# A block-sparse linear layer with a gated low-rank branch on eight cores: block-sum products moved behind later outputs, and 48 small extra matmuls in the first tiles

**Profiler page.** One profiled execution on the slowest core, in us unless ns is written; L12 is line 12 of the kernel. 1 busy time (PEld: TensorE's weight loads), 2 busy tenths in 40 slices (PEclk: granted clock), 3 DMA queues, 4 the chain that ended last, 5 costly groups with the idle time before them and its releaser, 6 DMA issues.

```text
span 1148.2 us, 14608 instructions; the slowest of 8 cores (1141.5 to 1148.2 us)
## 1 busy us (share of the span) xinstructions
PE 1073.6 (94%) x4928; PEld 485.0 (42%) x4928; DVE 657.6 (57%) x781; ACT 111.3 (10%) x196; POOL 95.6 (8%) x115
## 2 busy tenths in 40 slices
PE   0688999969599999999999999999999999999998
PEld 0233444424244444444444444444444444444443
DVE  2368778776666666665656565656565655444111
ACT  4367752000000000000000000000000000000000
POOL 2246771000000000000000000000000000000000
PEclk9979999989799999999999999999999999999999
DMA  9999777999999999999999999999999999776210
GB/s 237 243 329 295 244 226 215 306 278 316 313 326 313 321 322 315 320 320 316 299 301 294 292 295 297 294 296 296 300 296 292 295 297 297 222 222 186 74 45 37
DMA packets 104618, 309.43 MB, mean 269 GB/s; under 512 B 12000, under 2 KB 13152, under 8 KB 104544
## 3 DMA queue, kind: packets, MB, share of 16 engines
q1 hardware_dynamic: 64944, 235.01, 67.6%
q10 hardware_dynamic: 37008, 67.19, 17.4%
q0 software_dynamic: 2592, 6.29, 3.5%
HBM read 281.18 MB, written 33.55 MB: 274 GB/s over the span
## 4 chain that ended last, share of the span: by engine, by line
PE 84%; DMA 9%; DVE 2%; issue 2%; POOL 1%; ACT 1%; SPq 0%; DVEq 0%; ACTq 0%; POOLq 0%
PE PS L761 73%; PE PS L709 6%; DMA STG<-wf 3%; PE PS L727 2%; PE PS L775 2%; DMA STG<-xs 1%; DMA XN<-xs 1%; DMA WR<-wqk 1%; DMA STG<-wa 1%; DMA STG<-mask 1%; POOL R L366 1%; DVE XN L546 1%; DVE MS L571 0%; ACT R L440 0%; DVE WR L603 0%
## 5 line engine op out<-in xcount | busy, mean ns | idle before, releaser
L761 PE MATMUL PS<-XN,WR 128*128 128x512 bf16 x4096 | 908.7, 380 | 0.0
L761 PEld LDWEIGHTS PS<-XN,WR 128*128 128x128 bf16 x4096 | 401.7, 98 | 483.9 <-issue 5.1
L587 DVE TENSOR_TENSOR STG<-STG,BME 128x1024 f32<-128x1024 f32 x127 | 154.8, 1219 | 48.0 <-DMA STG<-wa 46.9
L603 DVE TENSOR_TENSOR WR<-STG 128x1024 bf16<-128x1024 f32 x126 | 154.3, 1225 | 37.7 <-DMA STG<-wf 28.3
L571 DVE TENSOR_REDUCE MS<-STG 128x32 bf16<-128x1024 int32 (+1 forms) x122 | 145.9, 1199 | 17.4 <-DMA STG<-mask 16.1
L620 DVE SCALAR_TENSOR_TENSOR R<-PS,BIAS,R 128x512 f32<-128x512 f32 x70 | 52.4, 749 | 166.7 <-PE PS L775 166.7
L709 PE MATMUL PS<-WR,XN 128*128 128x512 bf16 x512 | 125.9, 404 | 16.2 <-DVE XN L546 14.6
L620 DVE SCALAR_TENSOR_TENSOR XR<-PS,BIAS,XR 128x512 f32<-128x512 f32 x58 | 43.4, 749 | 137.4 <-PE PS L775 137.4
L709 PEld LDWEIGHTS PS<-WR,XN 128*128 128x128 bf16 x512 | 52.2, 105 | 82.2 <-issue 32.0
L381 POOL DMA_DIRECT2D R<-BmT x8 | 4.3, 538 | 736.0 <-PE PS L775 705.6
L546 DVE STREAM_TRANSPOSE XN<-R 128x512 f32<-128x512 f32 x64 | 40.7, 684 | 15.8 <-POOL R L366 8.5
(11 more groups left out here) (64 smaller groups left out, 232.6 us busy)
## 6 DMA issues: line engine op xcount, KB each, us to landing
STG<-wa SPq DMA_DIRECT2D x127, 512.0 KB, 6.5
STG<-wf SPq DMA_DIRECT2D x126, 512.0 KB, 7.6
STG<-mask SPq DMA_DIRECT2D x122, 512.0 KB, 7.0
R<-xr ACTq DMA_DIRECT2D x70, 256.0 KB, 6.8
out<-R ACTq DMA_DIRECT2D x70, 256.0 KB, 5.0
XN<-xs SPq DMA_DIRECT2D x32, 512.0 KB, 15.0
XR<-xr ACTq DMA_DIRECT2D x58, 256.0 KB, 6.6
out<-XR ACTq DMA_DIRECT2D x58, 256.0 KB, 5.1
```

Source lines behind the costliest of these rows:

```text
L587: v.tensor_tensor(w4, w4, bass.AP(blk_on.tensor, blk_on.offset, [list(blk_on.ap[0]), [1, 32], [0, 32]]), op=ALU.mult).then_inc(S["v_mul"], 1)
L603: v.tensor_tensor(WR.ap()[:, (u % RING) * 1024:(u % RING + 1) * 1024], stage(("w", u)), stage(("W", u)), op=ALU.add)\
L761: mm = t.matmul(out_bank(j).rearrange("p (t k) -> p t k", t=4), WR.ap()[:, at:at + 128], xn[:, 4 * g:4 * g + 4, 8 * v + b, :], start=(v == ...
```

**Timings so far.**

- time before, median of 3 runs: 1148.79 us (1147.73 to 1318.24)
- the profiled execution: 1149.78 us, its slowest core's span 1148.2 us
- spans of the eight cores: 1141.5 to 1148.2 us, granted clock 0.980 to 0.982
- TensorE busy: 1073.6 us (94%)
- VectorE busy: 657.6 us (57%)
- chain that ended last, by engine: TensorE 84%, DMA 9%, VectorE 2%, issue 2%
- TensorE in 230 to 258 us: busy 17.49 of 28, clock 0.87, DMA share 0.90
- TensorE in 287 to 316 us: busy 16.93 of 29, clock 0.76, DMA share 0.99
- TensorE in 316 to 1000 us: busy throughout, clock 1.00, DMA share 0.97 to 1.01
- TensorE in 57 to 86 us: busy 25.25 of 29, clock 0.78, DMA share 0.99
- idle of TensorE where the small matmuls go, in order: 3.29, 3.19, 3.47 and 3.16 us
- its matmuls behind these idle times: 8 in 2.52, 16 in 6.38, 4 in 1.86 and (after one join) 36 in 9.85, 24 in 6.90 us

**Task.**

```python
xn = _layernorm(x)                                   # x: (8, 2048, 4096), one batch element a core

# sparse branch: the mask switches 32x32 blocks of the weight on or off
bm = mask.reshape(Nb, 32, Kb, 32).sum(axis=(1, 3)) > 0
w = (weight.reshape(Nb, 32, Kb, 32) * bm[:, None, :, None]).reshape(N, K)
attn = einsum('bsk,nk->bsn', xn, w) + bias

# dense branch, with a gated low-rank term (E=8, DK=32, R=16)
q = einsum('bsi,ni->bsn', xn, Wq); k = einsum('bsi,ni->bsn', xn, Wk)
gate = softmax(einsum('bsed,bsed->bse', q, k) / sqrt(32))
h = einsum('bsi,eri->bser', xn, A)
ffn = einsum('bsi,oi->bso', xn, W) + b + einsum('bse,bser,eor->bso', gate, h, Bm)

out = x + attn + ffn
```

**Change tried.**

`blocks(2)` moves from behind output 5 to behind output 8, `blocks(3)` from behind 10 to behind 15. The later ones, which were behind 17, 23, 31, 39 and so on to 103, move to behind 21, 29, 37, 45 and so on to 109. `blocks(0)` and `blocks(1)` stay. On VectorE nothing is reordered. Twelve 256-column bf16 matmuls on the constant matrix `qm_sb` are put ahead of pieces (tile 0, piece 7), (2, 0), (3, 0) and (4, 7); they write PSUM bank 5, which nothing uses until `gen_h` starts it anew, and nobody waits for them.

```diff
+WARM_BEFORE = {(0, 7): 12, (2, 0): 12, (3, 0): 12, (4, 7): 12}
...
 def blocks_behind(j):
 
-    for h in range(2, NHALF):
-        summed = next(u for u in range(NU) if masks_by(u) >= 8 * h + 8)
-        at = next(step for step in range(NU) if mixed_by(step) > summed) + 2
-        assert at <= next(step for step in range(NU) if mixed_by(step) > 8 * h)
-        if at == j:
-            return h
-    return None
+    h = {8: 2, 15: 3}.get(j, (j + 11) // 8 if j > 15 and j % 8 == 5 else NHALF)
+    return h if h < NHALF else None
...
+    warm_sb = qm_sb.ap().bitcast(BF16)
...
+            def warm(n):
+
+                for _ in range(n):
+                    t.matmul(bank(5)[:, 0:256], warm_sb[:, 0:128], warm_sb, start=True, stop=True)
+
...
                 for piece in range(first, end):
+                    warm(WARM_BEFORE.get((ti, piece), 0))
                     for r in JOINED_BEFORE.get((ti, piece), ()):
                         join_stats(r)
                     gen(ti, piece)
```

**Effect.** The edit saved 2.2% of the run time.

The kernel with the change takes 1122.38 us (median of 4 runs, 1121.88 to 1122.63), against 1148.26 us before (4 runs). The ratio is 0.9777, 95% interval 0.9758 to 0.9796: 25.9 us or 2.2% faster. This slowest core is core 6 (before it was core 1), and all eight now lie between 1118.0 and 1120.9 us.

The account below looks back on a forecast made before the run. TensorE was taken to bound the kernel from 316 us to the end, with two idle waits just before. The sum was written as 1148.8 - 26.6 - 2 + 0.5 = 1120 us, range 1114 to 1127.

Parts of the forecast that it names:

- The waits vanish, 26.6 us: At blocks(2) and blocks(3), behind outputs 5 and 10: both TensorE waits should vanish, for 22.6 + 4.0 = 26.6 us.
- The clock's part, 4.0 us of it: Behind each wait, 32 matmuls at lower clock take 8.65 and 9.44 us against 7.07: 1.6 and 2.4 us more.
- The margin of the evacuations: Output j needs output j-7 evacuated: 4.4 us left at output 14, 5 to 8 us later; gain survives, thinly.
- The half us: The + 0.5 in the sum, for some gain lost in the thin margin before evacuations.
- The small matmuls, 2 us: In idle times of 3.2 to 3.5 us, 48 may keep clock up; slow stretches cost about 6 us; gain 0 to 5.

**Why the prediction was right, and where its sizes were off.**

TensorE's small products `blocks(h)` join across partitions the sums that VectorE makes of the masks, for eight weight units at a time, and times "behind `blocks(1)`" are counted from where that product starts, at about 231 us, to the end of the core's work.

The main cause of the gain is that TensorE no longer waits for mask sums. Before, it stood idle in its own instruction order behind outputs 5 and 10, for 10.51 and 12.07 us on the slowest core, until VectorE had summed masks that were needed only later, and the first output behind each wait ran partly at 1.2 GHz. With all block-sum products moved and no small matmuls the kernel took 1124.13 us, against 1148.87 us for the kernel before on the same chip; from `blocks(1)` to the end the cores took 888.8 instead of 913.5 us on average, with no wait of TensorE in between.

**The waits vanish, 26.6 us.** Right. The prediction added 22.6 us of waits and 4.0 us of slow matmuls on the slowest core. That core's rest behind `blocks(1)` was 915.7 us, and 888.7 us is what every core takes now: 27.0 us. On the average core the same term was 24.7 us, as the waits differ from core to core, which one core's profile did not show. The waits held up every later output: output 6, which uses the same weight units as outputs 4 and 5 ahead of it, started only behind `blocks(2)`. The Trainium skill ("TensorE: Matmul & The Clock Gate", section "Step-by-step: what each phase is for") says: "The MATMULs themselves stay in program order". The trace agrees: no matmul of output 6 ran during the 10.51 us.

**The clock's part, 4.0 us of it.** Right in mechanism, and its worth depends on the rest. When TensorE was kept busy with throwaway matmuls through most of both waits, the outputs behind them took 7.07 instead of 8.65 and 9.44 us at an unchanged DMA load. The granted clock had been 0.50 when they began (255 to 260 and 305 to 310 us) and was 1.00 now; these are the levels of 1.2 and 2.4 GHz, and what TensorE had done before was idle in the one case and multiply in the other. The Trainium skill ("TensorE: Matmul & The Clock Gate", section "What's actually happening") says that the clock gate goes by how busy the array has been recently. The runs agree: 0.50 behind idle time, 1.00 behind matmuls. But with the waits filled in this way the kernel gained only 1.9 us behind `blocks(1)`: what is saved ahead of a wait whose end is set elsewhere is waited for. Only when both waits are gone do the full 4.0 us count.

**The waits are one thing, not two prices.** The prediction's sum adds waits of 10.5 and 12.1 us as two terms. They add up only because both are removed. With `blocks(2)` alone moved, the first wait was gone and the second grew to 20.7 to 23.6 us, and the rest behind `blocks(1)` stayed at 913.6 us. With all products moved but `blocks(2)`, 12.3 us of the gain were missing. A wait ends when VectorE, at the pace at which the DMA delivers, has made the sum: `blocks(3)` ran at 301.2 to 307.1 us on the eight cores before, and at 302.3 to 309.7 us with `blocks(2)` alone moved, which is 72.8 and 72.6 us behind `blocks(1)` on average, though TensorE was there some 12 us earlier.

**What the prediction did not price: the later moves.** It spoke only of the two products that showed a wait. A TensorE that is 27 us earlier also meets the next product earlier: with `blocks(2)` and `blocks(3)` moved and the later ones left behind outputs 17, 23 and so on, `blocks(4)`, which had never waited, waited 19.0 to 22.2 us, and the kernel took 1147.02 us. So over nine tenths of the gain (22.4 of 24.7 us behind `blocks(1)`, mean of the cores) hang on moves of products for which the profile before showed no wait. The forecast time was right because the change had moved them all, not because the prediction had reasoned about them.

**The margin of the evacuations.** TensorE may start output j only when VectorE has evacuated output j-7 (added bias and residual, and freed its PSUM bank). The prediction saw that outputs brought forward could run into this, and counted 4.4 us at output 14. After the change output 7 was evacuated at 297.1 us and output 14 began at 303.5 us, so 6.3 us were left (core 6), and TensorE never waited there. The 4.4 us came from the core whose evacuation was the latest of the eight: 66.6 us behind `blocks(1)`, where the mean was 64.8 before and 63.9 after. VectorE kept the DMA's pace, and fell in step with TensorE only at output 79, at 775 us, instead of output 36 at 495 us. The half us that the prediction set aside for this was not needed: behind `blocks(1)` the cores take the same 888.7 to 888.9 us with and without the small matmuls.

**The small matmuls, 2 us.** The prediction gave the 48 small matmuls in the first tiles 2 us, by keeping the clock up. The size held, as far as it can be measured: the kernel with the moves alone took 1124.13 us, 1.75 us more than with both. Alone they made the kernel 0.8 to 3.0 us faster (ratio 0.9983), with the first stage ending at 230.4 us on average instead of 231.7; with the moves, it ended at 230.7 against 231.7 us. They keep the clock up in the first tiles: between 46 and 94 us it was 0.93 to 0.96 on the eight cores with them and 0.77 to 0.86 without. The reading behind the term was low: the five stretches of matmuls behind the idle times in question took 27.5 us before, where the same counts of matmuls at full clock take 19.8 us, so the slow stretches cost 7.7 us and not about 6. They took 22.7 us in the profile after, 4.8 us less, but the first stage ended only 1.0 us earlier on average. The matmuls wait there on VectorE, ScalarE and GpSimd, so much of it is given back as waits, and behind a wait of 2.93 us at 96.7 us the next 32 matmuls took 8.75 us, where before they took 7.07.

**The sum.** Predicted 1120 us, measured 1122.38. The terms, 1148.8 - 26.6 - 2 + 0.5, add up to 1120.7 and not to the 1120 that was written. The sum set terms read from one execution, whose time was 1149.78 us, against a median of 1148.79: from profiled execution to profiled execution the time fell by 27.4 us, near the forecast 28, and from median to median by 25.9. And it took them from the slowest core, which is not the slowest one after. Core 6, 4.8 us faster than core 1 before, sets the end now: its own waits and slow matmuls were 23.5 us, and its first stage ended 1.1 us later than in the profile before.

**What to carry to other kernels.**

When a wait on an engine that takes its work in program order is taken away, that engine arrives earlier at everything behind it, so follow it to the next places that wait for the same slow producer: a place that shows no wait in the profile may become the new one, and only when the whole row is moved is the time kept. Waits whose ends are set by one steady stream (here mask sums at the DMA's pace) are not prices to be added one by one; ask for each where its end is set. And a product whose input comes late but whose result is needed late belongs as late in the order as its user allows.

**What the runs showed of the hardware.**

- The lower clock lasts beyond the idle time: behind waits of 6.7 to 23.6 us the next 32 matmuls took 8.3 to 10.0 us instead of 7.07, and on one core of the kernel in which all products but `blocks(2)` were moved the two outputs after that still took 7.70 and 7.27 us.
- In the changed kernel all eight cores multiplied without a wait from 235 to 1110 us, the granted clock was 1.00 over these 875 us on each, and 33 matmuls of 512 columns took 7.12 us.
- In the stretches of the main stage in which VectorE waited for DMA (258 to 488 us before, 258 to 774 us after), each taken over 28 us or more, the 16 DMA engines had a share of 0.98 to 1.02 and moved 311 to 329 GB/s per core. The Trainium skill ("HBM Reference", section "Specifications (TRN2)") gives about 358 GB/s per core when both cores of a pair stream; the rate measured here stays 8 to 13% below it.
